# Self attention: eight tiles a block moved by accumulating transfers, one sum on TensorE, weighted values two tiles behind

## The chip, the core and the metric

One Trainium2 chip, one of its cores. The metric is the device time of one execution in microseconds (us), the median of several runs. The core has five engines, each with a queue of its own that it works through in order: TensorE (PE; PEld is its loading of weights), VectorE (DVE), ScalarE (ACT), GpSimd (POOL) and SyncE (SP). They meet only through semaphores. Matrix products land in PSUM (`ps`, eight banks of 128 x 512 floats). The engines issue transfers to 16 DMA engines that they share.

## What is computed

Two layers on an input of 4 images, 128 channels, 64 x 64 pixels, all in float32. The first is a contextual attention on patches. The second takes the 4096 pixels of an image as tokens of 128 numbers, adds self attention with 4 heads of 32, and then a layer of 64 experts. The change lies in the self attention:

```
qkv = (x @ W_qkv + b_qkv).reshape(b, n, H, D, 3)        # b=4, n=4096, H=4, D=32
q, k, v = ...                                           # (b, H, n, D) each
scores = einsum('bhnd,bhmd->bhnm', q, k) / sqrt(128)
att = softmax(scores, axis=-1)
out = einsum('bhnm,bhmd->bhnd', att, v)
out = out.transpose(0, 2, 1, 3).reshape(b, n, 128) @ W_proj + b_proj
```

## The kernel before

A loop runs over the four images: contextual attention, normalization and projection to keys, queries and values, self attention, choice of tokens for the experts. After the loop the experts run for all images. The self attention (function `self_attention`) is written engine by engine, with semaphores by hand, so the order of the lines is the order of each queue.

For one image the 4096 queries are cut into NC = 8 blocks of 512, and the 4096 keys into NT = 32 tiles of 128. A step t is one tile of keys against one block of queries for all four heads; i is the block and kt the tile, T = 256 steps in all. Softmax needs no maximum here (a bound on the scores is tested before), so exponentials are taken at once, and the division by their sum is done at the end.

Per step:
- **Scores** (`scores`, L1093, TensorE): three rounds of four matmuls (high and low parts of keys and queries), one head in each quarter of the array. Head 0 goes to bank 0, heads 1 to 3 to three banks of two sets that alternate. It waits until the first half of the exponentials of the step before has read bank 0.
- **Exponentials** (ScalarE): a first half of 512 columns (head 0, L1189) and a second half of 1536 (heads 1 to 3, L1195), both into one of 8 slots of a ring (`PR`, in the trace `ring`). A slot is taken again only when the weighted values of its tile are done and the tile is added or moved.
- **Weighted values** (`values`, L1105): four matmuls that add the tile's values, weighted by the exponentials, in bank 7. They run one tile behind the scores: in step t, after the scores of t + 1, the values of t - 1.
- **The sum over the keys.** 26 of 32 tiles are added on VectorE into S (`add_tile`, L1201; 25 adds, as the first takes two tiles). The other six (MOVED: tiles 1, 6, 11, 16, 21, 26) are added by DMA into M: POOL issues a plain copy for the first (L1084) and an accumulating transfer for each other one (L1086), each after the one before has landed. S and M have two buffers, for odd and even blocks.

At the end of a block bank 7 is used in turn for three things: the weighted values of the old block, the sums of the old block, the weighted values of the new one. So in the first steps of the next block ScalarE copies the weighted values out after the first half of tile 1 (`take_weighted`, L1173), TensorE sums M over the partitions into bank 7 in step 1 (`sum_moved`, L1121), adds the same of S in step 2 (`sum_added`, L1128), ScalarE copies the sums out after the first half of tile 3 (`take_sums`, L1177), and only then do weighted values go on: one tile in step 3, up to two in later steps until they are one tile behind again. SyncE takes the sums through DRAM to a layout in which VectorE inverts them (before tile 12) and back; VectorE divides (before tile 20). The projections of the first seven blocks come after the last step of an image, and the last block is finished in two halves.

The steps of TensorE, and POOL's part of the sums:

```python
for t in range(T):
    i, kt = t // NT, t % NT
    if t + 1 < T:
        scores(t + 1)
    if i and 1 <= kt < FIRST_VALUES:                    # FIRST_VALUES = 3
        if kt == 1:
            sum_moved(i - 1)
        else:
            sum_added(i - 1)
        continue
    for k in range(1 if not i or kt == FIRST_VALUES else 2):
        if due < t:
            values(due)
            due += 1
```

Of the kernel before, what the change touches and what calls it, by code (L numbers as in the profile page):

```python
# [20 lines left out]
ALU = mybir.AluOpType  # L21
# [7 lines left out]
NT = TOK // P  # L29
BANK = 512  # L30
NC = TOK // BANK
H = 4
D = 32
# [10 lines left out]
SCALE0 = 10.0  # L44
SCALE1 = float(P) ** -0.5
PBUFS = 8
MOVED = (1, 6, 11, 16, 21, 26)
ADDED = tuple(k for k in range(NT) if k not in MOVED)
NMOVE, NADD = len(MOVED), len(ADDED) - 1
QUAD = 4  # L50
LOGIT_BOUND = 64.0
EG = 4
# [966 lines left out]
def self_attention(nc, sem, X, ps, ones, wp, bp, khi, klo, qhi, qlo, V, PR, heads, inverse, z_d, zi_d):  # L1019
# [4 lines left out]
    with ExitStack() as tmp:  # L1024
        def sbt(name, shape, dt=f32):
            return tmp.enter_context(nc.sbuf_tensor(name, shape, dt))
        S = sbt("S", [P, 2, H * BANK])
        M = sbt("M", [P, 2, H * BANK])
        zc = sbt("zc", [P, H * BANK // P])
        HALF = BANK // 2  # L1030
        T = NC * NT
        FIRST_VALUES = 3

        def block(i):
            return slice(i * BANK, (i + 1) * BANK)
# [18 lines left out]
        def moves_through(t):  # L1054

            i, kt = t // NT, t % NT
            return i * NMOVE + MOVED.index(kt) + 1

        with nc.Block() as block_:
# [31 lines left out]
            @block_.tensor  # L1091
            def _(pe):
                def scores(t):  # L1093

                    i, kt = t // NT, t % NT
                    if t:
                        pe.wait_ge(sem("exp_done"), 2 * t - 1)
                    for k, (key, query) in enumerate(((khi, qhi), (klo, qhi), (khi, qlo))):
                        for h in range(H):
                            rows = slice(h * D, (h + 1) * D)  # L1100
                            last = nc.tensor.matmul(ps[:, wide_bank(t) + h - 1 if h else 0, :], key[rows, kt * P:(kt + 1) * P],  # L1101
                                                    query[rows, block(i)], start=(k == 0), stop=(k == 2))
                    last.then_inc(sem("scores_done"), 1)

                def values(t):  # L1105

                    i, kt = t // NT, t % NT
                    if kt == 0 and i:
                        pe.wait_ge(sem("sums_out"), i)
                    pe.wait_ge(sem("exp_done"), 2 * t + 2)  # L1110
                    for h in range(H):
                        last = nc.tensor.matmul(ps[h * D:(h + 1) * D, 7, :], V[:, kt, h * D:(h + 1) * D],  # L1112
                                                PR[:, t % PBUFS, h * BANK:(h + 1) * BANK], start=(kt == 0), stop=(kt == NT - 1))
                    last.then_inc(sem("pv_done"), 1)

                def sum_moved(i):

                    pe.wait_ge(sem("weighted_out"), i + 1)
                    pe.wait_ge(sem("tile_moved"), 16 * NMOVE * (i + 1))
                    for h in range(H):  # L1120
                        nc.tensor.matmul(ps[h * D:(h + 1) * D, 7, :], ones[:, 0:D], M[:, i % 2, h * BANK:(h + 1) * BANK],  # L1121
                                         start=True, stop=False)

                def sum_added(i):

                    pe.wait_ge(sem("tile_added"), NADD * (i + 1))
                    for h in range(H):
                        last = nc.tensor.matmul(ps[h * D:(h + 1) * D, 7, :], ones[:, 0:D], S[:, i % 2, h * BANK:(h + 1) * BANK],  # L1128
                                                start=False, stop=True)
                    last.then_inc(sem("block_summed"), 1)  # L1130

                def project(i):

                    pe.wait_ge(sem("heads_normed"), i + 1)
                    nc.tensor.matmul(ps[:, i % 7, :], wp[:], heads_of(i), start=True, stop=True).then_inc(sem("projected"), 1)

                def project_last():

                    for part in range(2):
                        pe.wait_ge(sem("heads_normed"), NC + part)  # L1140
                        if part == 0:
                            pe.wait_ge(sem("projection_added"), 2)
                        nc.tensor.matmul(ps[:, part, 0:HALF], wp[:], heads_of(NC - 1)[:, part * HALF:(part + 1) * HALF],
                                         start=True, stop=True).then_inc(sem("projected"), 1)

                scores(0)
                due = 0
                for t in range(T):
                    i, kt = t // NT, t % NT
                    if t + 1 < T:  # L1150
                        scores(t + 1)
                    if i and 1 <= kt < FIRST_VALUES:
                        if kt == 1:
                            sum_moved(i - 1)
                        else:
                            sum_added(i - 1)
                        continue
                    for k in range(1 if not i or kt == FIRST_VALUES else 2):
                        if due < t:
                            values(due)  # L1160
                            due += 1
                values(T - 1)
                for i in range(NC - 1):
                    project(i)
                sum_moved(NC - 1)
                sum_added(NC - 1)
                project_last()

            @block_.scalar
            def _(act):  # L1170
                def take_weighted(i):
                    act.wait_ge(sem("pv_done"), (i + 1) * NT)
                    nc.scalar.activation(heads_of(i), ps[:, 7, :], ACT.Copy).then_inc(sem("weighted_out"), 1)  # L1173

                def take_sums(i):
                    act.wait_ge(sem("block_summed"), i + 1)
                    nc.scalar.activation(inverse_of(i), ps[:, 7, :], ACT.Copy).then_inc(sem("sums_out"), 1)  # L1177

                for t in range(T):
                    i, kt = t // NT, t % NT  # L1180
                    if t >= PBUFS:
                        k = t - PBUFS
                        act.wait_ge(sem("pv_done"), k + 1)
                        if k % NT in MOVED:
                            act.wait_ge(sem("tile_moved"), 16 * moves_through(k))
                        else:
                            act.wait_ge(sem("tile_added"), adds_through(k))
                    act.wait_ge(sem("scores_done"), t + 1)
                    nc.scalar.activation(PR[:, t % PBUFS, 0:BANK], ps[:, 0, :], ACT.Exp, scale=SCALE1).then_inc(sem("exp_done"), 1)  # L1189
                    if i and kt == 1:  # L1190
                        take_weighted(i - 1)
                    if i and kt == FIRST_VALUES:
                        take_sums(i - 1)
                    s = wide_bank(t)
                    nc.scalar.activation(PR[:, t % PBUFS, BANK:H * BANK], ps[:, s:s + 3, :].rearrange("p a n -> p (a n)"),  # L1195
                                         ACT.Exp, scale=SCALE1).then_inc(sem("exp_done"), 1)
                take_weighted(NC - 1)

            @block_.vector
            def _(dve):  # L1200
                def add_tile(t):  # L1201
                    i, kt = t // NT, t % NT
                    r = ADDED.index(kt)
                    if r == 0:
                        return
                    dst = S[:, i % 2, :]
                    dve.wait_ge(sem("exp_done"), 2 * t + 2)
                    if r == 1:
                        if i >= 2:
                            dve.wait_ge(sem("block_summed"), i - 1)  # L1210
                        first = i * NT + ADDED[0]
                        nc.vector.tensor_tensor(dst, PR[:, first % PBUFS, :], PR[:, t % PBUFS, :], ALU.add).then_inc(sem("tile_added"), 1)  # L1212
                    else:
                        dve.wait_ge(sem("tile_added"), adds_through(t) - 1)
                        nc.vector.tensor_tensor(dst, dst, PR[:, t % PBUFS, :], ALU.add).then_inc(sem("tile_added"), 1)  # L1215

                def invert(i):
                    dve.wait_ge(sem("sums_packed"), 16 * (i + 1))
                    nc.vector.reciprocal(zc[:], zc[:]).then_inc(sem("sums_inverted"), 1)
# [10 lines left out]
                for t in range(T):  # L1230
                    i, kt = t // NT, t % NT
                    if i and kt == 12:
                        invert(i - 1)
                    if i and kt == 20:
                        divide(i - 1)
                    if kt in ADDED:
                        add_tile(t)
                for i in range(NC - 1):
                    add_out(i)
                dve.wait_ge(sem("block_summed"), NC)  # L1240
# [215 lines left out]
```

## Time and profile before

| | |
|---|---|
| median of three runs | 3527.7 us (3527.55 to 3530.02) |
| profiled execution | 3532.21 us, span 3530.5 us |
| TensorE busy | 3080.0 us, 87% |
| VectorE busy | 2727.1 us, 77% |
| ScalarE busy | 2403.8 us, 68% |
| POOL busy | 295.3 us, 8% |
| adds on VectorE, 128 x 2048 (L1212, L1215) | 800, 2292 ns each |
| second halves of the exponentials (L1195) | 1024, 1452 ns each |
| first halves (L1189) | 1024, 600 ns each |
| moved tiles (L1084, L1086) | 32 + 160, 1 MB each |

The four self attentions lie at about 275 to 800, 1106 to 1635, 1945 to 2475 and 2780 to 3310 us of the span. A busy share is a mean over all stages: for the change the stage is read by itself, from the timeline of one block's end. In the timeline a row gives the start and the length of an instruction (or of several merged, with their count), and in square brackets how long its engine sat idle before it and what ended that. Matmuls overlap, so a row's length is not its cost: the distance from one start to the next is.

### The profile page before, as it was taken

How to read it: one execution, taken by the hardware profiler on the slowest of the kernel's cores; microseconds unless marked ns; L12 is line 12 of the kernel's file. 1: busy time of each engine (PE TensorE's matmuls, PEld its weight loads, DVE VectorE, ACT ScalarE, POOL GpSimd, SP SyncE). 2: the span in 40 equal slices, each digit the busy share in tenths (PEclk: the TensorE clock that was granted, in tenths of full speed). 3: DMA queues.
4: the chain of work that ended last, by engine and by line, in shares of the span. 5: the costliest groups of instructions: out<-in, count | busy, mean ns of one | idle time of the engine just before them, and what ended most of it. 6: DMA issues, size and time to landing. Idle time of an engine off the chain costs nothing. (4 is left out here: it accounts for less than half of the span.)

```text
span 3530.5 us, 60964 instructions
## 1 busy us (share of the span) xinstructions
PE 3080.0 (87%) x25901; PEld 1418.2 (40%) x25901; DVE 2727.1 (77%) x2772; ACT 2403.8 (68%) x2786; POOL 295.3 (8%) x323
## 2 busy tenths in 40 slices
PE   5789999994978999996778999999497899999678
PEld 3643333333744333332654333333374433333244
DVE  4857998995757989988485799899575798999813
ACT  3229999983407999995422999998340799999510
POOL 1200000000100000000110000000010000000010
PEclk9899999996989999998789999999698899999879
DMA  0003544541001544442100354453100144544278
GB/s 28 0 0 85 113 101 100 113 90 61 1 0 41 107 100 106 107 101 63 37 0 0 88 112 100 101 114 88 61 1 0 44 104 100 110 104 100 63 285 325
DMA packets 60707, 287.39 MB, mean 81 GB/s; under 512 B 14896, under 2 KB 15312, under 8 KB 33408
## 3 DMA queue, kind: packets, MB, share of 16 engines
q0 software_dynamic: 32000, 218.12, 27.3%
q1 hardware_dynamic: 27264, 56.77, 4.8%
q10 hardware_dynamic: 1152, 8.39, 0.6%
q8 instruction: 211, 3.46, 0.4%
q14 instruction: 80, 0.66, 0.1%
HBM read 60.49 MB, written 21.43 MB: 23 GB/s over the span
## 5 line engine op out<-in xcount | busy, mean ns | idle before, releaser
L1215 DVE TENSOR_TENSOR S<-S,ring 128x2048 f32<-128x2048 f32 x768 | 1760.3, 2292 | 140.7 <-ACT ring L1195 73.3
L1195 ACT ACTIVATE ring<-ps 128x1536 f32<-128x1536 f32 x1024 | 1486.5, 1452 | 0.0
L1112 PE MATMUL ps<-ring,V 128*32 128x512 f32 x8192 | 1082.2, 606 | 1.1 <-ACT ring L1195 1.1
L1189 ACT ACTIVATE ring<-ps 128x512 f32<-128x512 f32 x1024 | 614.5, 600 | 51.6 <-PE ps L1101 28.6
L1101 PE MATMUL ps<-qhi,khi 32*128 32x512 f32 x4096 | 519.9, 497 | 50.4 <-ACT ring L1189 42.7
L1101 PEld LDWEIGHTS ps<-qhi,khi 32*128 32x128 f32 x4096 | 196.6, 182 | 911.9 <-ACT ring L1189 851.6
L1101 PE MATMUL ps<-qlo,khi 32*128 32x512 f32 x4096 | 415.6, 392 | 0.0
L1101 PE MATMUL ps<-qhi,klo 32*128 32x512 f32 x4096 | 413.8, 392 | 0.0
L1112 PEld LDWEIGHTS ps<-ring,V 128*32 128x32 f32 x8192 | 167.5, 108 | 393.3 <-issue 366.5
L1086 POOL DMA_DIRECT2D M<-ring x160 | 136.3, 852 | 1460.7 <-ACT ring L1195 1460.7
L769 PE MATMUL ps<-C,XT 128*128 128x512 f32 x512 | 220.8, 593 | 5.8 <-DVE C L677 5.8
L1101 PEld LDWEIGHTS ps<-qlo,khi 32*128 32x128 f32 x4096 | 200.8, 184 | 39.7
L1101 PEld LDWEIGHTS ps<-qhi,klo 32*128 32x128 f32 x4096 | 200.0, 185 | 0.0
L710 PE MATMUL ps<-low_hi,shifted 128*128 128x256 f32 (+2 forms) x864 | 190.4, 373 | 0.0
L257 ACT ACTIVATE ring<-ps 128x512 f32<-128x512 f32 x32 | 16.6, 621 | 250.3 <-PE ps L237 250.2
L710 PEld LDWEIGHTS ps<-low_hi,shifted 128*128 128x128 f32 x864 | 150.3, 197 | 25.2
L1212 DVE TENSOR_TENSOR S<-ring 128x2048 f32<-128x2048 f32 x32 | 73.3, 2292 | 103.5 <-ACT ring L1195 103.5
L769 PEld LDWEIGHTS ps<-C,XT 128*128 128x128 f32 x512 | 96.9, 190 | 130.1 <-issue 120.5
L729 PE MATMUL ps<-diag,e 128*128 128x128 f32 x512 | 79.5, 321 | 59.2 <-issue 59.2
L684 DVE SCALAR_TENSOR_TENSOR X<-ps,X 128x512 f32<-128x512 f32 x32 | 22.1, 692 | 131.7 <-PE ps L769 131.7
L830 ACT ACTIVATE stage<-ps 128x1024 f32<-128x1024 f32 x32 | 32.9, 1029 | 121.7 <-PE ps L729 121.7
L807 ACT ACTIVATE xg<-ps 128x896 f32<-128x896 f32 (+6 forms) x28 | 16.7, 598 | 136.5 <-PE ps L718 133.7
(251 smaller groups left out, 2671.2 us busy)
## 6 DMA issues: line engine op xcount, KB each, us to landing
M<-ring POOLq DMA_DIRECT2D x192, 1024.0 KB, 7.0
W<-in_L_ffn_weight_dram POOLq DMA_DIRECT2D x16, 1024.0 KB, 9.9
W<-in_L_ffn_weight_dram SPq DMA_DIRECT2D x16, 1024.0 KB, 14.0
X<-in_x_dram SPq DMA_DIRECT2D x16, 512.0 KB, 6.4
t_scratch<-X SPq DMA_DIRECT2D x4, 2048.0 KB, 7.2
inverse_over_qlo<-zi_scratch SPq DMA_DIRECT2D x112, 64.0 KB, 2.0
tin<-t_scratch SPq DMA_DIRECT2D x3, 2048.0 KB, 12.3
out_dram<-tin ACTq DMA_DIRECT2D x6, 1024.0 KB, 3.9
```

The lines of the kernel that those rows point to most:

```text
L684: nc.vector.scalar_tensor_tensor(half, ps[:, 4 * a + 2 * i + n, :].rearrange("p (r c) -> p r c", c=LOW), 0.25, half, ALU.mult, ALU.add).th ...
L710: last = nc.tensor.matmul(ps[:, 2 * (pt % 2) + n, (lo - 4 * n) * P:BANK], shifted[wt][v][:, pt + u, :, :].rearrange("p q c -> p (q c)"), w ...
L729: last = nc.tensor.matmul(ps[:, k, (lt % 4) * P:(lt % 4 + 1) * P], e[pt % 2][:, lt * P:(lt + 1) * P], diag[pt % 2][:], start=True, stop=True)
L769: last = nc.tensor.matmul(ps[:, 4 * a + 2 * i + n, :], XT[:, a, i, t, :], C[i][:, t, 16 * n + 1 + a:16 * n + 17 + a, :], start=(a == 0 and ...
L830: nc.scalar.activation(stage[q % 2][:, :, :, 1:1 + LOW], ps[:, k:k + 2, :].rearrange("p k (a r c) -> p (k a) r c", r=ROWS, c=LOW), ACT.Cop ...
L1086: pool.dma_start(M[:, i % 2, :], PR[:, t % PBUFS, :], accum_op=ALU.add).then_inc(sem("tile_moved"), 16)
L1101: last = nc.tensor.matmul(ps[:, wide_bank(t) + h - 1 if h else 0, :], key[rows, kt * P:(kt + 1) * P], query[rows, block(i)], start=(k == 0 ...
L1112: last = nc.tensor.matmul(ps[h * D:(h + 1) * D, 7, :], V[:, kt, h * D:(h + 1) * D], PR[:, t % PBUFS, h * BANK:(h + 1) * BANK], start=(kt = ...
L1189: nc.scalar.activation(PR[:, t % PBUFS, 0:BANK], ps[:, 0, :], ACT.Exp, scale=SCALE1).then_inc(sem("exp_done"), 1)
L1195: nc.scalar.activation(PR[:, t % PBUFS, BANK:H * BANK], ps[:, s:s + 3, :].rearrange("p a n -> p (a n)"), ACT.Exp, scale=SCALE1).then_inc(s ...
L1212: nc.vector.tensor_tensor(dst, PR[:, first % PBUFS, :], PR[:, t % PBUFS, :], ALU.add).then_inc(sem("tile_added"), 1)
L1215: nc.vector.tensor_tensor(dst, dst, PR[:, t % PBUFS, :], ALU.add).then_inc(sem("tile_added"), 1)
```

## The change

- Eight tiles of a block are moved, not six: tiles 0, 4, 8, 12, 16, 20, 24, 28, every fourth one. 24 tiles are added on VectorE in 23 adds.
- A 24th add, `add_moved`, at the end of each block, adds M to S once the last moved tile has landed. The sum on TensorE is then of S alone: `sum_moved` and `sum_added` become `sums`, four matmuls in step 2 of the next block, which waits for this add.
- The weighted values run two tiles behind the scores. So the old block's last values are made in step 1 of the next block instead of step 0, and ScalarE copies them out after the first half of tile 2 instead of tile 1. The copy of the sums stays after the first half of tile 3. Step 3 has one tile of values, and later steps up to two until the values are two tiles behind.

```diff
-MOVED = (1, 6, 11, 16, 21, 26)
+MOVED = (0, 4, 8, 12, 16, 20, 24, 28)
-NMOVE, NADD = len(MOVED), len(ADDED) - 1
+NMOVE, NADD = len(MOVED), len(ADDED)
...
-        FIRST_VALUES = 3
+        VALUES_BEHIND, FIRST_VALUES = 2, 3
...
-                def sum_moved(i):
+                def sums(i):

                     pe.wait_ge(sem("weighted_out"), i + 1)
-                    pe.wait_ge(sem("tile_moved"), 16 * NMOVE * (i + 1))
-                    for h in range(H):
-                        nc.tensor.matmul(ps[h * D:(h + 1) * D, 7, :], ones[:, 0:D], M[:, i % 2, h * BANK:(h + 1) * BANK],
-                                         start=True, stop=False)
-
-                def sum_added(i):
-
                     pe.wait_ge(sem("tile_added"), NADD * (i + 1))
                     for h in range(H):
                         last = nc.tensor.matmul(ps[h * D:(h + 1) * D, 7, :], ones[:, 0:D], S[:, i % 2, h * BANK:(h + 1) * BANK],
-                                                start=False, stop=True)
+                                                start=True, stop=True)
...
-                    if i and 1 <= kt < FIRST_VALUES:
-                        if kt == 1:
-                            sum_moved(i - 1)
-                        else:
-                            sum_added(i - 1)
+                    if i and kt == FIRST_VALUES - 1:
+                        sums(i - 1)
                         continue
-                    for k in range(1 if not i or kt == FIRST_VALUES else 2):
-                        if due < t:
+                    ready = min(t - VALUES_BEHIND, i * NT - 1 if i and kt < FIRST_VALUES else T - 1)
+                    for k in range(1 if i and kt == FIRST_VALUES else 2):
+                        if due <= ready:
                             values(due)
                             due += 1
-                values(T - 1)
+                while due < T:
+                    values(due)
+                    due += 1
                 for i in range(NC - 1):
                     project(i)
-                sum_moved(NC - 1)
-                sum_added(NC - 1)
+                sums(NC - 1)
...
-                    if i and kt == 1:
+                    if i and kt == VALUES_BEHIND:
                         take_weighted(i - 1)
...
+                def add_moved(i):
+
+                    dst = S[:, i % 2, :]
+                    dve.wait_ge(sem("tile_moved"), 16 * NMOVE * (i + 1))
+                    dve.wait_ge(sem("tile_added"), NADD * (i + 1) - 1)
+                    nc.vector.tensor_tensor(dst, dst, M[:, i % 2, :], ALU.add).then_inc(sem("tile_added"), 1)
+
...
                     if kt in ADDED:
                         add_tile(t)
+                    if kt == NT - 1:
+                        add_moved(i)
```

## Rows read from the trace of the kernel before

**Rows 1.** The page's first part: busy time of each engine

```profile
PE 3080.0 (87%) x25901; PEld 1418.2 (40%) x25901; DVE 2727.1 (77%) x2772; ACT 2403.8 (68%) x2786; POOL 295.3 (8%) x323
```

**Rows 2.** List of waits: engine, line, releaser: us in total, times, longest

```profile
PE ps L1101 <- ACT ring L1189: 42.7, 64, 0.9
```

**Rows 3.** Timeline of ScalarE, first image, end of the first block

```profile
339.19 0.60 ACT L1173 ACTIVATE heads_over_qhi<-ps 128x512 f32<-128x512 f32 x1 [0.32 <-PE ps L1112]
339.69 1.45 ACT L1195 ACTIVATE ring<-ps 128x1536 f32<-128x1536 f32 x1
341.02 0.60 ACT L1189 ACTIVATE ring<-ps 128x512 f32<-128x512 f32 x1
...
343.71 0.60 ACT L1177 ACTIVATE inverse_over_qlo<-ps 128x512 f32<-128x512 f32 x1 [0.25 <-PE ps L1128]
...
350.04 0.60 ACT L1189 ACTIVATE ring<-ps 128x512 f32<-128x512 f32 x1 [0.73 <-PE ps L1101]
...
403.04 0.60 ACT L1173 ACTIVATE heads_over_qhi<-ps 128x512 f32<-128x512 f32 x1 [0.34 <-PE ps L1112]
```

**Rows 4.** Timeline of TensorE, the same stretch and two ordinary steps

```profile
339.95 1.07 PE L1121 MATMUL ps<-M,ones 128*32 128x512 f32 x8
341.67 0.51 PE L1101 MATMUL ps<-qhi,khi 32*128 32x512 f32 x4 [0.66 <-ACT ring L1189]
...
342.57 1.06 PE L1128 MATMUL ps<-S,ones 128*32 128x512 f32 x8
343.57 0.50 PE L1101 MATMUL ps<-qhi,khi 32*128 32x512 f32 x4
...
346.19 0.51 PE L1101 MATMUL ps<-qhi,khi 32*128 32x512 f32 x4 [0.66 <-ACT ring L1189]
...
347.09 1.92 PE L1112 MATMUL ps<-ring,V 128*32 128x512 f32 x16
348.94 0.50 PE L1101 MATMUL ps<-qhi,khi 32*128 32x512 f32 x4
...
351.69 0.51 PE L1101 MATMUL ps<-qhi,khi 32*128 32x512 f32 x4
...
355.50 0.50 PE L1101 MATMUL ps<-qhi,khi 32*128 32x512 f32 x4
...
357.39 0.51 PE L1101 MATMUL ps<-qhi,khi 32*128 32x512 f32 x4
```

**Rows 5.** Timeline of VectorE: three adds of tiles behind one another

```profile
345.68 7.09 DVE L1215 TENSOR_TENSOR S<-S,ring 128x2048 f32<-128x2048 f32 x3 [0.39 <-ACT ring L1195]
```

**Rows 6.** View of line 1086, the 160 accumulating transfers: issue to landing

```profile
DMA to landing us min/median/max: 6.9/7.2/9.2
```

**Rows 7.** View of line 1084, the 32 plain copies: issue to landing

```profile
DMA to landing us min/median/max: 4.4/4.6/6.6
```

**Rows 8.** Timeline of POOL: three issues

```profile
352.28 0.85 POOL L1086 DMA_DIRECT2D M<-ring  x1 [10.29 <-ACT ring L1195]
...
445.45 0.83 POOL L1086 DMA_DIRECT2D M<-ring  x1 [8.64 <-ACT ring L1195]
455.11 0.84 POOL L1086 DMA_DIRECT2D M<-ring  x1 [8.83 <-ACT ring L1195]
```

**Rows 9.** View of line 1086, the one issued at 445.45 (to 9.14)

```profile
DMA to landing us min/median/max: 9.1/9.1/9.1
```

**Rows 10.** Timelines of ScalarE and VectorE: end of the first image's attention

```profile
781.95 1.45 ACT L1195 ACTIVATE ring<-ps 128x1536 f32<-128x1536 f32 x1
783.84 4.69 DVE L1215 TENSOR_TENSOR S<-S,ring 128x2048 f32<-128x2048 f32 x2
788.45 4.69 DVE L1228 SCALAR_TENSOR_TENSOR X<-ps,bp,X 128x512 f32<-128x512 f32 x7
```

**Rows 11.** Windows: length, busy of PE, PEld, DVE, ACT, POOL, granted clock, DMA

```profile
330.00:780.00 450.00, 440.86 (x4632) 151.09 (x4624) 408.17 (x191) 435.09 (x466) 33.31 (x42) 1.00 0.48 105
796.60:803.40 6.80, 4.12 (x16) 3.43 (x17) 2.78 (x10) 1.26 (x3) 0.00 (x0) 0.50 0.32 134
```

## Prediction, made before the changed kernel was built

> **What bounds the kernel now.** The page's first part comes first: TensorE is busy for 87% of the span [rows 1], but that is a mean over several stages, and the change touches only the self attention, 256 steps of one 128-row tile in each of four images. So the next view is the timeline of that stage. In a steady step TensorE starts the scores of one tile at 355.50 and those of the next at 357.39 [rows 4], 1.89 us apart, with no idle bracket between: 12 score matmuls (0.90, as from 341.67 to 342.57) and 4 of weighted values (the other 0.99). ScalarE's two exponentials need less: where TensorE is not in the way the first half of a tile starts 1.33 after the second half of the one before (339.69, 341.02 in [rows 3]), and a second half can start 0.50 after a first, 1.83 in all. So TensorE sets the pace of a steady step.
>
> A block is 32 such steps, and from one copy of the weighted values to the next it takes 403.04 - 339.19 = 63.85 [rows 3]. 32 x 1.897 is 60.69; the other 3.16 are lost where a block ends, and the starts of the scores show where [rows 4]. The sum of the moved tiles (339.95) is followed by 0.66 of idling until scores at 341.67; the same idling stands before 346.19, since ScalarE puts a copy between two exponentials each time. Then two steps carry two tiles of weighted values each, 346.19 to 348.94 and 348.94 to 351.69, 2.75 instead of 1.90. So: 0.72 + 0.72 + 0.86 + 0.86 = 3.16. The list of waits agrees on the idling: 64 times, 42.7 us in all, for the first half of an exponential [rows 2].
>
> **What the change takes away.** The turn of a block is walked through again with rows 3 and 4, shifted by one step, since the copy of the weighted values comes after tile 2 instead of tile 1. Let it stand at 339.19. The second half of tile 2 starts at 339.69, the first half of tile 3 at 341.02. TensorE puts the only sum where the first one stood, 339.95, and a sum is taken 1.14 after it starts (342.57 to the copy at 343.71), so at 341.09. The copy of the sums can follow its exponential without a wait, at 341.02 + 0.50 = 341.52. The second half of tile 3 then starts at 342.02, the first half of tile 4 at 343.35, ends at 343.95, and the scores of tile 5 start at 344.0, as 341.67 follows the end of 341.02 + 0.60. One step with two tiles of values follows (2.75: 346.75), then ordinary ones: 348.64 and 350.54, where the scores of tile 8 start. Today's walk from the same 339.19, one tile earlier in number, has 351.69 there. **The turn gains 1.15**, provided that the sum can start at 339.95. If the 0.66 of idling stays whole at the second copy it is 0.9; if that idling goes too, 1.6. I take 1.15, as every step of it has a row. A block would then take 62.70. There are 7 turns in each of 4 images: 28 x 1.15 = 32.2 us.
>
> The adds of VectorE fall from 25 to 24 a block, one of them the new add of the moved sum. That is worth nothing by itself: three adds take 7.09 [rows 5] against four steps of 7.59, so VectorE starts each group of three fresh. SyncE's small transfers for the inverse hang on the copy of the sums and have until tile 20; a moved tile is now nearly always in flight beside them. If the inverse comes 1 to 2 us too late there, VectorE is late by that and makes up 0.5 in each group; this lies beneath the lateness below, and I cost it at nothing.
>
> **What the change adds.** The one sum needs the moved tiles in S. So the last transfer (tile 28) must land, VectorE adds M (2.29, 2.4 with its wake), and TensorE waits for that with the scores of tile 4 queued behind it, and through them the whole stage. How late may the landing be? The copy of the sums stands at 341.52 + 62.70 = 404.22 at the next turn; minus 1.14 for the sum, 2.4 for the add and 0.07 for a wake this is 400.6. The exponentials of tile 8 end at 350.54 + 1.10 + 0.50 + 1.45 = 353.59 (scores to first half as from 348.94 to 350.04), those of tile 28 20 steps later at 391.5, and those of tile 31 at 397.2. The adds of tiles 29 to 31 end at 393.4 + 7.09 = 400.5, so VectorE itself is in time.
>
> The transfers are not. Each waits for the landing of the one before. One that adds lands 6.9 to 9.2 us after its issue, median 7.2 [rows 6]; over these 160 the mean is 7.55, and 90 of them are over 7.06. The plain copy that opens a block lands after 4.6 [rows 7]. What a follower loses is seen where one was late: issued at 445.45, landed 9.14 later [rows 9], the next is issued at 455.11, 0.52 after the landing [rows 8]; so it is in 10 of 10 such places. (After an exponential POOL issues sooner: 352.28, 0.29 after the end that rows 3 give, 350.04 + 0.50 + 1.45.) Today a moved tile comes every 5 steps, 9.48 us, and a late one is caught up. Every 4 steps is 7.59, and 7.55 + 0.52 = 8.07: the row of transfers falls behind by half a microsecond each time. From tile 8, issued at 353.59 + 0.29 = 353.88, six transfers and five wakes later: 353.88 + 45.3 + 2.6 = 401.8, **1.2 us past 400.6**. That is at the mean; with six landings at a time drawn from the 160, a quarter of the turns has no lateness and a tenth over 3.6, with a mean of 1.5, since what a quick block has left over is not saved up. Bounds: every landing at 6.9 gives none (tile 28 alone: 391.8 + 6.9 = 398.7), and a mean of 7.9, as the slowest of the 32 blocks have today, gives 353.88 + 47.4 + 2.6 - 400.6 = 3.3. I take 1.5, from the 160. The next block's copy makes good for the lateness (4.6 in a slot of 7.59 and a turn of 2), so it does not grow from block to block, and a ring slot, asked for again 8 tiles or 15 us later, still comes free in time; so the second tile of lag in the weighted values, which holds a slot 1.9 longer, costs nothing. Behind the new add on VectorE stand the next block's adds. The first of them needs tile 2, whose exponentials end 6.6 after those of tile 31; the new add ends 5.8 to 8 after them, and the 1.4 are made up before tile 5, the third add of that block.
>
> The lateness stands in TensorE's queue, so it counts in full: 28 x 1.5 = 42 us against 32.2.
>
> **The end of each image.** Today the adds end at 783.84 + 4.69 = 788.5, 5.1 after the last exponential (781.95 + 1.45), and the seven adds of the projection start behind them at 788.45 [rows 10]. Afterwards VectorE has three adds and the new one behind the last landing: 397.2 to 400.6 + 2.4 = 5.8 after it in time, 7.3 with the lateness. So 2.2 later, four times: 9 us. At the start of an image one group of values leaves a step that may wait for it and comes back at the end, behind VectorE: 0 to 0.9 each; I take 2 us off in all.
>
> **Sum:** -32.2 + 42 + 9 - 2 = +17 us on this execution of 3532.2 (span 3530.5). The three runs have a median of 3527.7, 4.5 lower, so 3545 (3532.2 + 17 - 4.5).
>
> **Rivals.**
> *The transfers keep pace.* If chained transfers land in 6.9 to 7.0, as 70 of 160 do, 6.95 + 0.52 = 7.47 stays under 7.59, nothing is late, and -32.2 + 4 x 0.7 - 2 = -31: 3496; with 0.4 of lateness, 3509. Against it: the median is already over the limit of 7.06. For it: landings group at 6.9 and well above 7, so what delays a transfer is an event, and it need not strike a chained one as often.
> The Trainium skill ("DMA: Bandwidth & Descriptors", section "Anatomy of one DMA — SWDGE (gpsimd) path") fits a transfer issued by GpSimd with 2.0 us plus its bytes over 436 GB/s, so an estimate of 4.4 us for 1 MB; by that rule nothing is late and the time is this rival's 3496. The trace agrees for the plain copy (4.6) and not for the one that adds (7.2).
> *Just even.* A lateness of 0.75 to 1.2 lies within 7 us of no change, as 32 turns and ends cost 32 us for each microsecond. That is about the value at the mean landing.
> *Far behind.* SyncE's transfers and everything else that shares the DMA engines now always meet a moved tile; with a mean landing of 7.9 the lateness is 3 and the sum 28 x 1.85 + 4 x 3.7 - 2 = +65: 3592.
> *The clock.* TensorE's granted clock is 1.00 through an image's attention [rows 11], where it is busy for 440.86 of 450 us and idles for 0.66 at a time, and 0.50 (1.2 GHz) right behind the attention's end, where it waits for VectorE and is busy for 4.12 of 6.80. Waiting for the sum it would idle for 1.5 and a little more. If the clock then falls for as long as there, 6.8 us at half speed lose 3.4: 28 x 3.4 = 95 on top, 3640. The Trainium skill ("TensorE: Matmul & The Clock Gate", section "Why this matters for your kernels") names idling between bursts as what halves the clock.
>
> **How the numbers follow.** The forecast (lateness 1.2 to 2.5) has 0.50, far behind 0.10, the clock 0.04: slower by over 0.2% (7 us, about what a measurement of this kernel can tell from no change) 0.64. Just even 0.14. In pace (lateness under 0.75) 0.22: faster. The forecast's own range is 3535 to 3576. The range to hold 8 in 10 goes from a lateness of 0.4 (3508, rounded) to 3 (3590), with about a tenth left out on each side.
>
> **What would show it.** POOL's issues from tile 12 on start 0.5 after a landing, not 0.3 after an exponential; the add of M starts at a landing and not at the end of an add; TensorE idles before the sum by 1 to 2 us beyond the present 0, and before the scores of tile 5 by some 0.4; one step in a block, not two, carries two tiles of values; blocks differ in length by up to 4 us, where today they agree within 0.05. I am wrong if the add of M starts behind an add in most blocks (then faster), if blocks are all equal, or if the granted clock is under 1.00 at the turns.

## The result and the profile after

The changed kernel takes **3592.6 us**, the median of six executions (3571.7 to 3597.5), against 3528.1 of the kernel before beside it: a ratio of 1.0171 [1.0147, 1.0196]. It is slower, as forecast, but by 60 (by the ratio) to 64 us (by the medians) and not by 17. The median lies 2.6 us above the upper end of the range; the ratio applied to the 3527.7 from which the forecast started gives 3588, just inside. The profiled execution was the quickest of the six (3571.7, span 3569.9), so the next paragraphs account for 39.4 us more span; two more profiles below, of slower executions, account for most of the rest.

The page's first part, of the kernel after, with its row for the new add (line 1214) and for the small transfers of the inverse; to be held against [rows 1]:

```profile
PE 3087.3 (86%) x25645; PEld 1427.4 (40%) x25645; DVE 2653.8 (74%) x2740; ACT 2405.9 (67%) x2786; POOL 349.5 (10%) x387
...
L1214 DVE TENSOR_TENSOR S<-S,M 128x2048 f32<-128x2048 f32 x32 | 73.4, 2292 | 59.3 <-DMA M<-ring 58.9
...
inverse_over_qlo<-zi_scratch SPq DMA_DIRECT2D x112, 64.0 KB, 5.1
```

VectorE has 73 us less to do and the kernel is slower. Before its new adds it sits idle for 59.3 us in all, and a transfer into M ends nearly all of that. The list of waits (engine, line, releaser: us in total, times, longest) shows who else waits:

```profile
POOL M L1086 <- DMA M<-ring: 419.1, 57, 8.3
...
DVE S L1214 <- DMA M<-ring: 58.9, 28, 3.7
PE ps L1121 <- DVE S L1214: 58.6, 31, 3.9
```

POOL's row is the chain: counted over all 252 issues that follow another, 184 came 0.4 to 0.6 after a landing, as against 10 of 188 before. The other two rows are its last link: the landing of tile 28 holds VectorE's add, and the add holds TensorE's sum. The view of line 1086 (issue to landing) has hardly moved from [rows 6]; the mean over the 224 is 7.57, where 7.55 was worked with:

```profile
DMA to landing us min/median/max: 6.9/7.5/9.2
```

**One turn.** The end of the first block again, engine by engine, as in [rows 3, 4]. POOL's issues (start, length, and in brackets the idling before and what ended it):

```profile
319.23 0.84 POOL L1086 DMA_DIRECT2D M<-ring  x1 [7.10 <-DMA M<-ring]
326.97 0.83 POOL L1086 DMA_DIRECT2D M<-ring  x1 [6.90 <-DMA M<-ring]
334.39 0.84 POOL L1086 DMA_DIRECT2D M<-ring  x1 [6.59 <-DMA M<-ring]
```

The last exponentials of the block, then the add and, on ScalarE, the copy of the sums:

```profile
335.45 1.45 ACT L1187 ACTIVATE ring<-ps 128x1536 f32<-128x1536 f32 x1
...
347.45 0.60 ACT L1169 ACTIVATE inverse_over_qlo<-ps 128x512 f32<-128x512 f32 x1 [3.45 <-PE ps L1121]
```

```profile
343.02 2.29 DVE L1214 TENSOR_TENSOR S<-S,M 128x2048 f32<-128x2048 f32 x1 [2.81 <-DMA M<-ring]
```

And TensorE from the sum on:

```profile
345.46 1.94 PE L1121 MATMUL ps<-S,ones 128*32 128x512 f32 x8 [3.06 <-DVE S L1214]
347.32 0.80 PE L1101 MATMUL ps<-qhi,khi 32*128 32x512 f32 x4
...
350.77 0.80 PE L1101 MATMUL ps<-qhi,khi 32*128 32x512 f32 x4
...
353.94 0.50 PE L1101 MATMUL ps<-qhi,khi 32*128 32x512 f32 x4
```

The issue at 334.39 landed 8.6 us later, at 343.00, which is 6.10 after the end of the block's last exponentials (335.45 + 1.45 = 336.90). The add starts 0.02 behind it, the sum 2.44 behind that, after 3.06 of idling. Then the sum takes 1.94 and not the 1.07 of [rows 4], and the windows say why (length; busy time of PE, PEld, DVE, ACT, POOL; granted clock; DMA share; GB/s):

```profile
340.00:344.90 4.90, 2.40 (x32) 0.72 (x24) 2.09 (x2) 3.67 (x5) 0.56 (x1) 1.00 0.22 57
344.90:351.70 6.80, 6.24 (x36) 2.11 (x40) 4.89 (x3) 3.77 (x4) 0.18 (x1) 0.50 0.36 137
```

TensorE waited for 3.06 us, and the granted clock was 0.50 (1.2 GHz) for the next 6.8.

**All turns.** Let a turn's loss be the time from the scores of a block's tile 0 to those of its tile 12, less 12 steps of 1.897. At full clock it is 2.00 + max(0, landing after the last exponentials - 3.42), within 0.03, in all 14 such turns of this profile: 2.00 is the 3.16 of before less the forecast gain, and 3.42 is the forecast limit (400.6 - 397.2 = 3.4). In the other 14 turns the granted clock fell, and 1.26 more was lost on average: 0.84 in the nine where it was down for 3.4 us, 2.03 in the five where it was down for 6.8. Summed over the profiled execution, and over a third profile further down whose execution is nearer the median (a start is the first block's tiles 0 to 31, an end the time from an image's last exponentials to the first add of its projection):

| | forecast | profile, 3569.9 | third profile, 3586.7 |
|---|---|---|---|
| 28 turns without the old sum | -32.2 | -32.5 | -32.5 |
| landings too late | 28 x 1.5 = +42 | 28 x 1.67 = +46.7 | 28 x 2.03 = +56.8 |
| clock at turns | 0 (a rival) | +17.7, 14 turns | +14.7, 11 turns |
| ends of images | +9 | +11.2 | +14.7 |
| starts of images | -2 | +2.3 | +3.2 |
| outside the attentions | 0 | -6.1 | -0.8 |
| sum | +17 | +39.3 (span: +39.4) | +56.1 (span: +56.2) |

### The profile page after: what moved, and what is told of

Its sections match the earlier page's. It is cut to its first block and busy times, and to the rows that moved or that the text cites. A ratio compares the mean times of both kernels' runs of the same rounds, so it can differ in the third digit from the quotient of the medians.

```text
span 3569.9 us, 60516 instructions
## 1 busy us (share of the span) xinstructions
PE 3087.3 (86%) x25645; PEld 1427.4 (40%) x25645; DVE 2653.8 (74%) x2740; ACT 2405.9 (67%) x2786; POOL 349.5 (10%) x387
## 5 line engine op out<-in xcount | busy, mean ns | idle before, releaser
L1207 DVE TENSOR_TENSOR S<-S,ring 128x2048 f32<-128x2048 f32 x704 | 1613.7, 2292 | 237.6 <-ACT ring L1187 192.9
L1112 PE MATMUL ps<-ring,V 128*32 128x512 f32 x8192 | 1098.9, 612 | 0.0
L1086 POOL DMA_DIRECT2D M<-ring x224 | 190.6, 851 | 1650.2 <-ACT ring L1187 837.5
L1214 DVE TENSOR_TENSOR S<-S,M 128x2048 f32<-128x2048 f32 x32 | 73.4, 2292 | 59.3 <-DMA M<-ring 58.9
```

Source lines behind the costliest of these rows:

```text
L1086: pool.dma_start(M[:, i % 2, :], PR[:, t % PBUFS, :], accum_op=ALU.add).then_inc(sem("tile_moved"), 16)
L1214: nc.vector.tensor_tensor(dst, dst, M[:, i % 2, :], ALU.add).then_inc(sem("tile_added"), 1)
```

## The experiments

The theory: the chain of accumulating transfers ends late, and its lateness counts in full; the clock adds to it. The rivals are that the new add waits for VectorE's own adds, that the second tile of lag or the new order of TensorE costs, that the loss is in the number of transfers whatever their kind, and that the clock is the main thing. Unless said otherwise the edit is to the changed kernel, and a time is the median of four executions with its ratio to the kernel before beside it.

**Transfers of the same size that don't add.**

```diff
-pool.dma_start(M[:, i % 2, :], PR[:, t % PBUFS, :], accum_op=ALU.add).then_inc(sem("tile_moved"), 16)
+pool.dma_start(M[:, i % 2, :], PR[:, t % PBUFS, :]).then_inc(sem("tile_moved"), 16)
```

> All eight moved tiles go by plain copies, none is added to M: this leaves out seven of the eight from the sum; the number of transfers, their order, their waits and the new add on VectorE stay. Theory (the row of accumulating transfers falls behind): a copy lands 4.6 us after its issue, 5.1 with the wake, well under the 7.59 of four steps, so the last one lands about 0.8 us before the last exponential of the block ends, the new add starts right behind an add, a turn loses 2.0 us instead of 3.16, the clock stays at 1.00 at every turn: 28 x 1.16 = 32 us less than before, some 5 given back at starts and ends, so 3501 us, ratio 0.992. Rival (the new add between the last tile and the sum is what is late, or eight transfers slow the other engines): the sum still starts 7 us or more after the last exponential, 3550 us or more.

3500.6 us, 0.993 [0.9913, 0.9946]. Line 1086, then VectorE and TensorE at the first turn:

```profile
DMA to landing us min/median/max: 4.2/4.6/6.6
```

```profile
335.15 7.09 DVE L1207 TENSOR_TENSOR S<-S,ring 128x2048 f32<-128x2048 f32 x3 [0.50 <-ACT ring L1187]
342.34 2.29 DVE L1214 TENSOR_TENSOR S<-S,M 128x2048 f32<-128x2048 f32 x1
```

```profile
344.78 1.06 PE L1121 MATMUL ps<-S,ones 128*32 128x512 f32 x8 [0.36 <-DVE S L1214]
346.07 0.50 PE L1101 MATMUL ps<-qhi,khi 32*128 32x512 f32 x4 [0.23 <-ACT ring L1181]
...
348.39 0.51 PE L1101 MATMUL ps<-qhi,khi 32*128 32x512 f32 x4 [0.36 <-ACT ring L1181]
...
351.15 0.50 PE L1101 MATMUL ps<-qhi,khi 32*128 32x512 f32 x4
```

The add of M now follows the other adds without a gap. No issue waits for a landing, no turn loses clock, all 28 turns lose 2.00, and a block takes 62.70, the forecast figure to the last digit. As many transfers of as many bytes, in the same order: what makes the changed kernel late is how long one that adds takes to land. The other parts of the change are sound, and worth 1.16 a turn. The Trainium skill ("DMA: Bandwidth & Descriptors", section "Anatomy of one DMA — SWDGE (gpsimd) path") gives the fit from which the prediction estimated 4.4 us for 1 MB and 3496 for the kernel: these rows agree with it for plain copies (4.6), and the time that it led to is within 5 us of the kernel that has only those.

**The eight tiles alone.** The kernel before, with its two sums and one tile of lag:

```diff
-MOVED = (1, 6, 11, 16, 21, 26)
+MOVED = (0, 4, 8, 12, 16, 20, 24, 28)
```

> The kernel before with one edit: eight moved tiles (0, 4, ..., 28) instead of six; two sums, no new add, weighted values one tile behind. Theory: the row of transfers falls behind as in the changed kernel (last landing 5.0 us after the last exponential on the mean), here TensorE itself waits for the landing ahead of the sum of M, at 3.5 after the last exponential, and 0.66 of idling behind that sum takes up the rest; so about 1.1 us a turn late, the clock falls at a few turns, VectorE ends 1.8 earlier at the end of an image: 28 x 1.1 + 8 - 7 = +32, 3558 us (3540 to 3575). Rival (the one sum, the new add or the later values cost, not the eighth tile): not slower than before, 3515 to 3530.

3579.4 us, 1.0157 [1.0136, 1.0179]: a miss by 21. TensorE at the first turn:

```profile
344.51 1.06 PE L1121 MATMUL ps<-M,ones 128*32 128x512 f32 x8 [2.67 <-DMA M<-ring]
345.51 0.51 PE L1101 MATMUL ps<-qhi,khi 32*128 32x512 f32 x4
...
346.41 1.07 PE L1128 MATMUL ps<-S,ones 128*32 128x512 f32 x8
```

The last landing comes 5.25 after the last exponentials on the mean of the 28 turns, against a limit of 4.14 here, since the sum of M needs no add first: a mean lateness of 1.26 (28 x 1.26 = 35.3), and nine turns with the clock down (14.5). So a loss of this size comes with the eight tiles alone. I had taken too little of either term. Beside a late chain the other parts of the change bring nothing: with them a turn loses 4.30 to 4.56 instead of 4.95, but the ends of images take 14 to 18 us more in all, as the add of M stands in them, and the ratios (1.0171 and 1.0162) are no better than 1.0157.

**Fewer accumulating transfers, or M summed on TensorE.** First seven moved tiles, most of them five steps apart; then eight, but with the sum of M as a second group of matmuls in the same step, with no add on VectorE:

```diff
-MOVED = (0, 4, 8, 12, 16, 20, 24, 28)
+MOVED = (0, 4, 9, 14, 19, 23, 28)
```

> Seven moved tiles (0, 4, 9, 14, 19, 23, 28) instead of eight, four of the gaps five steps wide. Theory: 7.55 + 0.52 = 8.07 fits into 9.48, what two gaps of four lose is made up, and the last tile lands some 2.2 us after the last exponential, before the 3.4 where it costs. VectorE has 24 adds and the new one, 59.8 of a block's 62.7 and 0.8 for the inverse: it ends 0 to 0.8 late. So a turn loses 2.0 to 2.8, the clock stays at 1.00: 28 x 0.36 to 1.16 less, 3500 to 3522 us. Rival (the one sum and the later values cost by themselves): slower than before, 3545 or more.

```diff
-NMOVE, NADD = len(MOVED), len(ADDED)
+NMOVE, NADD = len(MOVED), len(ADDED) - 1
...
                     pe.wait_ge(sem("tile_added"), NADD * (i + 1))
                     for h in range(H):
-                        last = nc.tensor.matmul(ps[h * D:(h + 1) * D, 7, :], ones[:, 0:D], S[:, i % 2, h * BANK:(h + 1) * BANK],
-                                                start=True, stop=True)
+                        nc.tensor.matmul(ps[h * D:(h + 1) * D, 7, :], ones[:, 0:D], S[:, i % 2, h * BANK:(h + 1) * BANK],
+                                         start=True, stop=False)
+                    pe.wait_ge(sem("tile_moved"), 16 * NMOVE * (i + 1))
+                    for h in range(H):
+                        last = nc.tensor.matmul(ps[h * D:(h + 1) * D, 7, :], ones[:, 0:D], M[:, i % 2, h * BANK:(h + 1) * BANK],
+                                                start=False, stop=True)
...
-                    if kt == NT - 1:
-                        add_moved(i)
```

> Eight moved tiles, but M is not added to S on VectorE: TensorE sums S and then M in the same step, so the last landing is needed only after the four matmuls of S. Theory: S is ready 3.3 us after the last exponential, its matmuls start at 5.4, those of M need the landing at 6.3 instead of 3.4, which only the latest of today's landings (mean 5.1, largest 7.0) miss; the copy of the sums comes 0.4 later than without lateness. A turn loses 2.4 to 2.6, the clock stays at 1.00 nearly everywhere: 28 x 0.6 = 18 less, and at the ends of images VectorE is 2 us earlier each: 3500 to 3512 us. Rival (more transfers cost by contention): same as the changed kernel, 3570 to 3600.

Seven tiles: 3509.5, 0.9955 [0.9938, 0.9972]. Two groups: 3513.2, 0.9958 [0.9941, 0.9974], a microsecond above what was expected. With seven the last landing comes at 2.85 on the mean, within the limit, and the add of M waits for it for next to nothing; with two groups it still comes at 5.19, but the matmuls of M start only 6.35 after the last exponentials, behind those of S, and follow without idling. The wait for M with seven, and TensorE at the first turn with two groups:

```profile
DVE S L1214 <- DMA M<-ring: 1.0, 5, 0.3
```

```profile
344.42 1.07 PE L1121 MATMUL ps<-S,ones 128*32 128x512 f32 x8
345.31 1.04 PE L1125 MATMUL ps<-M,ones 128*32 128x512 f32 x8
346.28 0.50 PE L1101 MATMUL ps<-qhi,khi 32*128 32x512 f32 x4
```

Neither kernel loses clock at a turn (mean loss 2.30 and 2.46). So the lateness goes by either way: a chain with slack, or a later place for what needs its last link.

**The clock.** TensorE is given eight matmuls with no use, into bank 7 ahead of the wait for the add:

```diff
                     pe.wait_ge(sem("weighted_out"), i + 1)
+                    for _ in range(2 if i < NC - 1 else 0):
+                        for h in range(H):
+                            nc.tensor.matmul(ps[h * D:(h + 1) * D, 7, :], ones[:, 0:D],
+                                             V[:, 4 * h:4 * h + 4, :].rearrange("p a n -> p (a n)"), start=True, stop=True)
                     pe.wait_ge(sem("tile_added"), NADD * (i + 1))
```

> The changed kernel, with two groups of four matmuls of no use (the ones against the values, into bank 7, overwritten by the sum) ahead of the wait for the new add at each turn, 1.85 us of work. Theory: the granted clock falls because TensorE waits there (at 14 of 28 turns in the profile, 1.26 us each beyond the lateness). With the work it stays at 1.00 at nearly all turns; lateness under 1.4 is paid as 1.4: a turn loses 2.0 plus about 2.05, so 8 us less than the profiled execution of the changed kernel and 20 to 30 less than its median, 3565 us. Rival (the clock falls for another reason, as the transfers): still low at half of the turns and the time 10 to 25 us longer than the changed kernel, 3600 or more.

3562.2 us, 1.01 [1.008, 1.012]; 3565 was expected. TensorE at the first turn, then a window of the second image's attention with the added matmuls, and the same window of the kernel after:

```profile
343.95 1.92 PE L1121 MATMUL ps<-V,ones 128*32 128x512 f32 x16
346.95 1.07 PE L1125 MATMUL ps<-S,ones 128*32 128x512 f32 x8 [1.07 <-DVE S L1218]
```

```profile
1140.00:1630.00 490.00, 483.14 (x5068) 165.38 (x5068) 425.09 (x199) 471.32 (x504) 50.10 (x61) 1.00 0.63 135
```

```profile
1140.00:1630.00 490.00, 471.89 (x4848) 161.64 (x4848) 415.42 (x195) 461.61 (x493) 48.54 (x60) 0.97 0.62 133
```

More work on TensorE, and less time: the granted clock stays at 1.00 in every turn, and the mean loss falls from 4.30 to 3.73 (28 x 0.57 = 16, by which the turns are shorter; the span is 8.0 shorter, so the rest took some 8 more in that execution, half of it at the ends of images). The 16 are not the clock alone: its 17.7 are gone, the lateness was 1.43 in this execution instead of 1.67 (6.7 less), and the added matmuls cost 0.30 a turn (8.4), as up to 1.3 is paid for them where a landing is in time. The clock is a real term, and the smaller one in these two profiles.

**Six moved tiles with the rest of the change.** Does VectorE have room for its new add?

```diff
-MOVED = (0, 4, 8, 12, 16, 20, 24, 28)
+MOVED = (1, 6, 11, 16, 21, 26)
```

> The changed kernel with the moved tiles of before (1, 6, 11, 16, 21, 26); one sum, the new add, weighted values two tiles behind. Theory: the transfers are in time, but VectorE now has 26 adds of 2.39 and 0.8 for the inverse, 62.9 us in a block that could take 62.7; its new add ends some 7.7 after the last exponential instead of 5.8, a turn loses 3.85 instead of 3.16, TensorE's wait of 2 us lets the clock fall at some turns: 28 x 0.69 + 0 to 18 + 10 for the ends of images, 3555 to 3575 us. The new add starts behind an add, not at a landing. Rival (only a late landing matters): a turn loses 2.0, 3500 us.

3566.1 us, 1.011 [1.0093, 1.0127]. VectorE at the first turn, and the wait at the sum:

```profile
327.12 16.67 DVE L1207 TENSOR_TENSOR S<-S,ring 128x2048 f32<-128x2048 f32 x7
343.89 2.29 DVE L1214 TENSOR_TENSOR S<-S,M 128x2048 f32<-128x2048 f32 x1
```

```profile
PE ps L1121 <- DVE S L1214: 60.1, 28, 2.5
```

The transfers land 1.95 before the last exponentials end here, and TensorE waits for the add as long as in the changed kernel (58.6), since the add stands behind seven others. A turn loses 3.78 at full clock, and the clock falls at 8 turns. The moving of more tiles is what makes room for the add. Between six, where VectorE is late, and eight, where the chain is, lies seven.

**Seven, with the division out of the way.** With seven the add starts 3.73 after the last exponentials, 0.3 later than with the plain copies, behind a run of adds in which the division of the block before (tile 20) takes its place too. It is moved to tile 2 of the block after next:

```diff
-                    if i and kt == 20:
+                    if i >= 2 and kt == 2:
+                        divide(i - 2)
+                    if i == NC - 1 and kt == 20:
                         divide(i - 1)
```

> Seven moved tiles as before in this study, and the division of a block's weighted values goes from tile 20 of the next block to tile 2 of the one after it, where VectorE idles. With seven tiles the new add starts 3.73 after the last exponential instead of 3.42, since VectorE ends late. Theory: without the division in the middle it ends in time, only the latest landings (3.8) are still seen; a turn loses 2.05 to 2.15 instead of 2.30, 28 x 0.2 = 5 to 6 us less than with seven tiles: 3504 us, ratio 0.994. Rival (what is left with seven tiles comes from the landings): no change, 3509.

3506.6 us, 0.9939 [0.9923, 0.9956]: the quickest kernel here that computes the whole function, 22 us below the kernel before beside it (3528.7) and 86 below the changed one. Its interval overlaps that of seven alone, so the division's own share is not settled by the times; the traces show a loss of 2.16 a turn against 2.30.

**The same with one tile of lag.** What is the second tile of lag worth?

```diff
-        VALUES_BEHIND, FIRST_VALUES = 2, 3
+        VALUES_BEHIND, FIRST_VALUES = 1, 3
```

> Seven moved tiles with the division at tile 2, one sum and the new add, but the weighted values one tile behind the scores, as before the change; so the copy of the weighted values comes after tile 1 again and no matmuls of values or sums stand in step 1. Theory: dropping the second sum saves TensorE 1 us of work in step 1, where it then waits for ScalarE; the sum, its copy, the two steps with two tiles of values and both spells of idling stand as before, so a turn loses 3.16 again, 28 x 1.0 more than with two tiles of lag: 3528 to 3536 us, as before the change. Rival (one sum less is worth a microsecond by itself, and the lag adds little): 3505 to 3512.

3544.1 us, 1.0047 [1.003, 1.0064], 37.5 above the kernel with two tiles. TensorE at a turn of the second image:

```profile
1182.92 0.50 PE L1101 MATMUL ps<-qhi,khi 32*128 32x512 f32 x4
...
1185.54 0.51 PE L1101 MATMUL ps<-qhi,khi 32*128 32x512 f32 x4 [1.65 <-ACT ring L1181]
...
1190.05 0.51 PE L1101 MATMUL ps<-qhi,khi 32*128 32x512 f32 x4 [0.66 <-ACT ring L1181]
```

Here the step that had the sum of M is empty, and TensorE idles in it for 1.65. At full clock a turn loses 3.20, what it lost before the change (3.16): one sum less on TensorE is worth nothing until the lag puts weighted values in its place. The miss of 8 is the clock once more: it fell at 11 turns, as in the window 537.90 to 541.30, where TensorE is busy throughout at 0.51. All 28 turns have the same idling of 1.65, and the clock fell at only 11 of them; in the changed kernel it stayed up at a turn with 3.04 of idling and fell at one with 1.74. So the length of the wait alone does not decide it, and what does stays open.

**Two more profiles of the changed kernel.** The first profile was of its quickest execution, so the kernel was profiled twice more; the second time it was timed again too.

> The changed kernel once more, for a second profile: its six times lie between 3571.7 and 3597.5 and the one profiled was the fastest. Theory: a turn loses 2.0 plus what the landing is over 3.42 behind the last exponential, plus 1.3 where the granted clock falls, so a time near 3592 goes with a mean lateness of 1.7 to 2.1 and a low clock at 16 to 22 of the 28 turns. Rival: the rest of the kernel (outside the attention) varies by 20 us between executions.

> The changed kernel again, timed and with a third profile. Theory: what differs between executions is how many landings are late, so its times spread over 10 us and more, where kernels whose transfers are in time spread over 5 to 10 at most; a turn of the profile loses 2.0 plus the lateness again, 4.3 to 4.8 on the mean, with 14 or more turns at a low clock; median 3575 to 3595. Rival (the chip of the first measurement was slower for this kernel): all times within 4 us of 3577.

The first of these executions took 3577.0, with a mean lateness of 1.86 and 15 turns with the clock down (18.0 us); it was not one of those near 3592 that the expectation describes. The second time gave 3587.1 (3583.1 to 3588.5), 1.0162 [1.0145, 1.0179]: the median and the loss of a turn (4.56) as expected, but a spread of 5.4 instead of 10 or more, and 11 turns with the clock down instead of 14. Its profile, 3586.7 of span, is the last column of the table above, and its wait for M is the longest:

```profile
DVE S L1214 <- DMA M<-ring: 72.6, 29, 5.8
```

Longer executions have later landings: 1.67, 1.86, 2.03 for spans of 3569.9, 3575.1, 3586.7. But these are not the whole of it: of the 16.8 between the first and the third, turns and ends of images make 10.7, and the stages outside the attentions 5.3. The four executions of the kernel without accumulation lie within 7 us (3498.9 to 3506.0), the first six of the changed one within 26, the four of its second timing within 5.4. The last 4 us up to the median of 3592.6 have no profile, and are not accounted for.

## Why the prediction was right in direction, and short in size

**What held.** The walk through the turn: 1.15 forecast, 1.16 measured, 62.70 for a block. The limit for the last landing: 3.4 forecast, 3.42 measured. That the chain falls behind: 7.57 + 0.52 in a slot of 7.59. That the lateness counts in full, that it doesn't carry over to the next block, that the ring and the second tile of lag cost nothing. VectorE in time was a close thing: 24 adds just fit, as seven and six tiles show, and SyncE's transfers for the inverse grew from 2.0 to 5.1 us (medians of the two pages) with no loss left for them in the table above.

**The lateness was mis-sized**, 1.5 against 1.67 to 2.03 (5 to 15 us). The prediction began its row of six transfers with tile 8 issued 0.29 after its exponentials. Measured means over the 28 turns of each profile are 0.46 to 0.62, because the transfer of tile 4, itself chained, had sometimes not landed. The six landings took 45.5 to 45.8 instead of 45.3. And few turns were in time: 4 of 28 in the first profile, where independent draws had promised a quarter, so the mean of the lateness is that of the chain, with little cut off.

**The clock was left out of the sum**, and that is the step that failed; in the first profile it is the largest part of the miss, in the third it weighs as much as the lateness (14.7 and 56.8 - 42 = 14.8). The prediction had it as a rival, with a chance of 0.04 and 3.4 us at each of 28 turns, all or none. It fell at 11 to 15 turns, by the lateness of each (mean lateness 2.51 where it fell and 0.83 where it didn't, in the first profile), and cost 1.2 to 1.3 a turn. Two things make that less than 3.4. The forecast took a slow stretch of 6.8 us each time, and in nine of the 14 turns it lasted 3.4 (0.84 each, against 2.03 for the five of 6.8). And part of a slow stretch lies where TensorE would have waited for ScalarE anyway (0.23 and 0.36 in the rows of the plain copies); that this makes up what is left is argued, not shown. With 15 to 18 us the clock doubles the forecast excess by itself. A granted clock under 1.00 at the turns was one of the prediction's own signs of being wrong, and it came at 11 to 15 of the 28. The Trainium skill ("TensorE: Matmul & The Clock Gate", section "Why this matters for your kernels"), cited there for idling between bursts as what halves the clock, agrees with the run that fills the idling: 1.00 in every turn.

**The small terms.** Ends of images came to 11.2 and 14.7 instead of 9, by where four landings happened to fall: 5.3 to 6.1 after the last exponentials in the first profile, 5.8 to 8.2 in the third. Starts came to +2.3 and +3.2 instead of -2, and to -2.3 in the second profile, so the 2 us taken off are not to be seen in them. The stages outside the attentions, which the change doesn't touch, took 6.1 and 0.8 less than in the profile before; without that chance the first profile would be longer by 6.

**The rivals.** "In pace" described a kernel that exists, the one with plain copies, but not this one. "Far behind" gave 3592, nearly the time measured, for the wrong reason: it wanted a mean landing of 7.9 and a lateness of 3, and landings stayed at 7.6. The upper end of the range came from the same lateness of 3, so that the time falls almost on it is luck: the clock and the ends filled the room that the landings left.

## What to carry to other kernels

A row of transfers in which each waits for the one before has a period of its own, landing plus wake; compare that with the slot by the mean of the landings and not the median, and then look at what needs the last link, since a later place for that (or one transfer fewer) was worth more here (79 and 83 us) than all that the change was to save (32). TensorE, made to wait, also lost its clock at 11 to 15 of 28 turns here, so price a wait as its length plus the slow stretch behind it, turn by turn, instead of as a rival that comes whole or not at all.

## What was not expected of the hardware

A transfer that adds takes 6.9 us at least for 1 MB, and 7.5 in the median, where the plain copy takes 4.2 and 4.6, at the same bytes and in the same place of the same kernel. What goes with the step from 6.9 towards 9 shows in the DMA packets of the trace: the page counts the reads of instructions on the same 16 engines, in queues of their own. In the page of the kernel after (packets, MB, share of the 16 engines' span):

```profile
q0 software_dynamic: 41216, 285.23, 36.5%
...
q8 instruction: 211, 3.46, 0.4%
q14 instruction: 80, 0.66, 0.1%
```

They are few, some 6 in a block, but of the accumulating transfers of the kernel before 67 had no such read in flight between 1 us after their issue and their landing and landed after 6.94 on average (6.87 to 7.04), and 93 had one and landed after 8.00 (7.02 to 9.18); in the kernel after it is 6.98 (up to 7.72) for 78 and 7.89 for 146, less cleanly parted. In the kernel with plain copies the same count over line 1086 gives 4.52 for 123 and 5.17 for 101. The Trainium skill ("DMA: Bandwidth & Descriptors", section "Queues, rings and completion order") says that a DMA engine serves the queues for which it has work in turn, a packet at a time, which fits. It is a correlation in the traces: no run took the reads away, and a longer transfer has more time to meet one. If this is the event of which the first rival spoke, it strikes chained transfers no less often (146 of 224, against 93 of 160).
